# Attention with row maxima: order of the splits, the turns and the max tiles, and single value products at the end

### What is the reference?

```python
x = x + 0.5 * ffn(layernorm(x))      # x + shared MLP + top-2 of 16 experts, I = 64
x = x + attn(layernorm(x))
x = x + 0.5 * ffn(layernorm(x))

def attn(x):                         # 16 heads of 8 channels
    q, k, v = split(x @ W_qkv + b_qkv)
    bias = slopes[:, None, None] * minimum(idx[None, :] - idx[:, None], 0)
    scores = einsum('bhtd,bhsd->bhts', q, k) / sqrt(8) + bias[None]
    w = softmax(scores, axis=-1)
    return (einsum('bhts,bhsd->bhtd', w, v) as rows) @ W_proj + b_proj
```

### Which lines change?

The row maxima of a group are split in front of both own tiles from group 2 on (for group 1, between the two), and group 0 spreads the heads before it rounds the last rows of keys. The maxima are turned one unit sooner in groups 0 to 3. Max tiles may be up to 18 instead of 14 units ahead of the scores, with a slope of 4/3 instead of 5/4. In the last group two value products are issued one by one, in its sixth and eighth unit, and not together in the eighth.

```diff
--- before.py
+++ after.py
@@ -196,8 +196,8 @@
 
 PAIR = 2
 UNITS = GH * TPS // PAIR
-LEAD = 14
-TURN_AT = {0: 7, 1: 6}
+LEAD = 18
+TURN_AT = {0: 6, 1: 5, 2: 2, 3: 2}
 TURN_LATER = 3
 THIRD = 2 * UNITS
 SLOTS = 4
@@ -628,21 +628,22 @@
                 minus_mean(norm2[1])
                 for G in range(LAST):
                     p, g = divmod(G, NG)
+                    if G >= 2 and G + 1 < LAST:
+                        split_maxima(G + 1)
                     if G == 2:
                         round_rows(1, 1)
                     if G == 3:
                         round_rows(1, 3)
                     if p == 0:
                         own_tile(g, 0)
-                    if 1 < G + 1 < LAST:
+                    if G < 2:
                         split_maxima(G + 1)
                     if p == 0:
                         own_tile(g, 1)
-                    if G == 0:
-                        split_maxima(1)
-                        round_rows(0, 3)
                     if G + 1 < LAST:
                         heads_less_top(G + 1)
+                    if G == 0:
+                        round_rows(0, 3)
                     if G == 1:
                         round_rows(1, 0)
                     if G == 2:
@@ -1419,7 +1420,7 @@
                         if k > 0:
                             scores(u)
 
-                        ahead = min(u + LEAD + 1, 11 + 5 * u // 4, LAST * SLABS_TILES)
+                        ahead = min(u + LEAD + 1, 11 + 4 * u // 3, LAST * SLABS_TILES)
                         for b in range(done, ahead):
                             tile(b)
                         done = max(done, ahead)
@@ -1437,9 +1438,13 @@
                             values(1)
                         if k == TURN_AT.get(G, TURN_LATER) and G + 1 < LAST:
                             turn_maxima(G + 1)
-                        if k % 4 == 3 and u > 3:
+                        if k % 4 == 3 and 3 < u < LAST * UNITS - 1:
                             pv(u // 2 - 3)
                             pv(u // 2 - 2)
+                        if u == LAST * UNITS - 3:
+                            pv(LAST * TPS - 4)
+                        if u == LAST * UNITS - 1:
+                            pv(LAST * TPS - 3)
                         if k == 6 and G > 0:
                             turn_sums(G - 1)
                 for w in range(LAST * TPS - 2, LAST * TPS):
```

### What did one profiled run look like?

The page is one execution under the profiler, slowest core; times in us unless marked ns, Lnnn a source line. Parts: engine busy times, 40 slices in busy tenths (PEclk is TensorE's granted clock), DMA queues, the critical chain, the costliest instruction groups (busy, mean ns, idle before and its releaser), DMA issues.

```text
span 164.5 us, 2732 instructions; the slowest of 8 cores (161.0 to 164.5 us)
## 1 busy us (share of the span) xinstructions
PE 144.8 (88%) x848; PEld 93.0 (56%) x848; DVE 104.3 (63%) x296; ACT 90.8 (55%) x192; POOL 87.8 (53%) x144
## 2 busy tenths in 40 slices
PE   6959998999999999979988969698989698788982
PEld 2238656767766767645555546364645344558871
DVE  3358769698395666999667749367768211248871
ACT  3044596427528545948666536356666685504750
POOL 8170799598983678449535693912341510010770
PEclk9999999999999999999999999869999999999999
DMA  4999940000000252520212120000000000000000
GB/s 60 223 279 335 301 114 4 0 0 0 2 0 0 56 141 64 128 66 0 68 37 59 31 65 4 0 2 0 0 4 0 2 0 4 0 0 0 4 0 32
DMA packets 5661, 8.57 MB, mean 52 GB/s; under 512 B 816, under 2 KB 3312, under 8 KB 5520
## 3 DMA queue, kind: packets, MB, share of 16 engines
q1 hardware_dynamic: 5504, 8.33, 18.9%
q10 hardware_dynamic: 144, 0.08, 0.5%
HBM read 5.92 MB, written 0.13 MB: 37 GB/s over the span
## 4 chain that ended last, share of the span: by engine, by line
PE 52%; ACT 8%; DVE 7%; POOL 5%; issue 4%; POOLq 1%; DVEq 0%; ACTq 0%
PE psum L1372 10%; PE psum L1129 9%; PE psum L1313 7%; PE psum L1191 6%; PE psum L1352 6%; ACT probs L758 4%; DVE top L986 3%; PE psum L1210 2%; PE psum L1173 2%; PE psum L1384 2%; ACT x_n L674 2%; PE psum L1325 2%; POOL probs L559 2%; PE psum L1348 1%; DVE hidden L940 1%
## 5 line engine op out<-in xcount | busy, mean ns | idle before, releaser
L758 ACT ACTIVATE probs<-psum 128x512 f32<-128x512 f32 x64 | 35.3, 603 | 19.9 <-PE psum L1352 13.5
L434 POOL TENSOR_TENSOR hidden_low<-hidden,hidden_high 128x512 fp32r<-128x512 f32 (+3 forms) x25 | 28.9, 1157 | 15.9 <-ACT hidden_high L704 15.6
L986 DVE TENSOR_REDUCE top<-psum 128x1 f32<-128x512 f32 x32 | 21.0, 686 | 11.3 <-PE psum L1313 11.3
L1313 PE MATMUL psum<-k_rows,q_heads 128*128 128x512 f32 x64 | 26.5, 427 | 0.0
L993 DVE CUSTOM_DVE_ANT_0 silu<-psum,decay 128x512 f32<-128x512 f32 x32 | 20.3, 687 | 5.5 <-PE psum L1313 5.5
L704 ACT ACTIVATE hidden_high<-hidden 128x512 fp32r<-128x512 f32 (+3 forms) x27 | 14.9, 556 | 11.8 <-DVE hidden L940 11.8
L1352 PE MATMUL psum<-q_heads,k_rows 128*128 128x512 f32 x48 | 20.5, 458 | 0.5 <-ACT probs L758 0.3
L1129 PE MATMUL psum<-xT_high,w_gate_up_high 128*128 128x512 f32 (+1 forms) x51 | 19.7, 386 | 0.6 <-DVE w_gate_up_low L414 0.4
L940 DVE TENSOR_TENSOR hidden<-gated,psum 128x512 f32<-128x512 f32 (+1 forms) x24 | 14.2, 597 | 8.3 <-PE psum L1173 6.5
L528 POOL CAST q_heads<-q_turned 32x256 fp32r<-32x256 f32 x36 | 14.2, 396 | 9.1 <-ACT q_turned L751 6.7
L1129 PE MATMUL psum<-xT_low,w_gate_up_high 128*128 128x512 f32 (+1 forms) x51 | 18.2, 357 | 0.0
(11 more groups left out here) (135 smaller groups left out, 257.6 us busy)
## 6 DMA issues: line engine op xcount, KB each, us to landing
decay_exp<-in_decay_exp_dram SPq DMA_DIRECT2D x1, 1024.0 KB, 12.2
decay<-in_decay_dram SPq DMA_DIRECT2D x4, 256.0 KB, 7.5
raw_rows<-keys_high SPq DMA_DIRECT2D x8, 128.0 KB, 2.7
x<-in_x_dram SPq DMA_DIRECT2D x2, 256.0 KB, 7.2
probs<-in_down_dram SPq DMA_DIRECT2D x1, 512.0 KB, 7.4
probs<-in_gate_up_dram SPq DMA_DIRECT2D x1, 512.0 KB, 8.4
q_all<-in_q_all_dram SPq DMA_DIRECT2D x1, 512.0 KB, 9.0
raw_rows<-keys_low SPq DMA_DIRECT2D x4, 128.0 KB, 2.7
```

The lines of the kernel that those rows point to most:

```text
L434: eng.tensor_tensor(hid_parts[1][n % RING][rows, 0:F.width], hid[n % HID][rows, 0:F.width], hid_parts[0][n % RING][rows, 0:F.width].bitcas ...
L758: act.activation(probs[:, w % SLOTS, 2 * pair:2 * pair + 2], score_of(u).rearrange("p (j t) -> p j t", j=2), ACT.Exp).then_inc(exp_s, 1)
L986: dve.tensor_reduce(top[:, b:b + 1], tile_of(b), AX_X, ALU.max).then_inc(tile_free_s, 1)
L1313: pe.matmul(tile_of(b), q_heads[:, g, j, i * P:(i + 1) * P], k_rows[:, g, at:at + SLAB], start=True, stop=True).then_inc(tile_s, 1)
```

### What were the times without the change?

| | us |
|---|---|
| median of 3 runs | 165.21 |
| lowest and highest | 164.51, 168.46 |
| the profiled execution's own time | 166.35 |
| its span, slowest core (core 4) | 164.5 |
| spans of the other seven cores | 161.0 to 161.6 |
| TensorE busy in that span | 144.8 (88%) |
| VectorE, ScalarE, GpSimd busy | 104.3, 90.8, 87.8 |

### What was expected?

TensorE was taken to bound the attention, idling mostly ahead of the turns of the maxima. Terms of -5.3, -0.6, -0.4 and +0.4 us summed to -5.9 us, 165.2 to 159.3 us, range 157.0 to 162.0.

### Did it help?

The kernel now needs 3.7% less time.

The changed kernel takes 159.0 us (median of 4 runs, 158.9 to 161.79), the kernel before 165.26 us in the same comparison. The ratio is 0.9634, with a 95% interval of 0.9592 to 0.9676: 6.3 us less at the medians. The forecast was 159.3 us.

What follows compares the result with a forecast made beforehand.

Steps and rivals of the forecast that it cites:

- The main cause: Attention, TensorE: five turns of the maxima wait for GpSimd's split, 5.3 us together; the change should remove these waits.
- The two causes behind the waits: Turns of maxima: groups 3 and 4 wait behind GpSimd's own tile of 1.27 us, later groups for max tiles issued late.
- the maxima were there: Groups 3 and 4: the maxima were ready, but GpSimd was in an own tile of 1.27 us and split only afterwards.
- that term: Five turns of the maxima on TensorE: their waits for GpSimd's split go, -5.3 us.
- the cost of the moved tiles: Four max tiles of 0.23 us each fill TensorE-bound units; the units they leave can't shrink as much: +0.4 us.
- The sooner turns: Early attention: turning group 2's maxima a unit sooner frees the sums behind them, -0.6 us.
- The single value products: Last group: one value product leaves the closing run of 1.91 us for a unit where TensorE has time, -0.4 us.
- The sum: Whole kernel: all terms together give -5.9 us, from 165.2 to 159.3 us.
- The clock: Slowest core: only 0.66 of the clock for 5 us behind such waits; about 1.7 us may go with them.
- The low end of the range: Whole kernel: 157.0 us, which allows for the slowest core's clock loss of about 1.7 us going too.
- The feared other side: Attention: VectorE and ScalarE lose catch-up time, tiles block TensorE on buffers, scores wait for heads: 166 us; slower, chance 0.02.

### Why was the prediction right in its sum, and where it was wrong?

**The main cause.** The kernel is faster because five turns of the maxima on TensorE (for groups 3 to 7) no longer wait for GpSimd's split. The kernel before lost 5.3 us of idle time there; in the changed one TensorE is busy in all of 20 us in the middle of the attention. The new order on GpSimd and the longer, steeper lead, put into the kernel before without the rest, shorten the stretch from the first scores to the last turn of the sums from 65.61 to 59.80 us, 5.8 of the 6.4 us by which the whole change shortens it.

**The two causes behind the waits: right, but not one for each group.** The prediction held that two turns (groups 3 and 4) wait behind an own tile on GpSimd, with the maxima there, and three for a max tile issued too late. With the order alone 1.93 us went, with the lead alone 2.44 us, and with the lead alone those two turns still waited 1.52 and 1.63 us. What it had wrong is "the maxima were there": the two groups had both causes, one behind the other. With the order alone they still wait 0.71 and 0.62 us, and in the kernel before VectorE's merge for group 4 ended 0.14 us after the own tile had started. Hence the two edits bring 1.4 us more together than apart.

**The size of that term: too small.** The sum took 5.3 us, the idle time ahead of the five turns in the trace of the kernel before, and gave back 0.4 us for four max tiles that move into busier units, 4.9 us net. Measured were 5.8 us. Most of the 0.9 us is lost overlap: from the start of the product ahead of a turn to the start of the turn it is 7.4 us in total before and 1.5 us with the two edits, 5.9 us less, since the product behind a wait also loses its overlap with the one ahead (for group 5, 0.78 us from start to start for 0.61 us idle). The rest is the cost of the moved tiles. All but 0.1 us of the 5.9 us reached the stretch, so this cost, with all else that the edits did outside these five places, was 0.1 and not 0.4 us.

**The sooner turns: too small, and half of it not seen.** The prediction took 0.6 us, the wait of TensorE's turn of the first group's sums, and put it down to turning group 2's maxima sooner. With the turns back at the old units the stretch is 1.1 us longer, 1.0 us of it before the turn of the first sums. Turning group 2's maxima sooner is worth about 0.5 us of it; the turn's own wait shrank from 0.57 to 0.27 us only. The other 0.55 us is a term that the sum lacked: group 1's maxima, turned sooner, have their heads ready for the first scores, which otherwise wait 0.31 us. That wait is not in the kernel before; the longer lead brought it. For groups 3 and 4 the sooner turn is worth nothing.

**The single value products: the wrong sign.** The prediction moved one value product of the last group out of the closing run of products into "a unit in which TensorE has time" and took 0.4 us for it. It costs 0.5 to 0.6 us: with the two products together again in the last group's eighth unit the stretch falls from 59.22 to 58.65 us. The step that failed is the free time. TensorE does idle 0.56 us close by, at the turn of the sums one unit later, but because ScalarE still has to copy the sums of the group before out of the very bank that the product has to write. The product waits 0.89 us for it and holds up the last two scores. Put behind that turn of the sums it doesn't wait, but delays the last scores, and ScalarE with them, 0.61 us; that is still 0.3 us worse than the two together.

**The sum.** Two terms too small by 0.9 and 0.5 us and one wrong by about 1.0 us the other way nearly cancel: 5.9 us forecast, 6.4 us on the stretch, 6.3 us at the medians. The main path was right; that the time was met within 0.3 us is luck in the sizes.

**The clock.** The prediction left room for 1.7 us more if a fall of one core's clock to a mean of 0.66 for 5 us, behind two of these waits, went with them. It did cost that core about 1.5 us (9.01 us between two turns, 7.53 us on a core at full clock). Whether the waits caused it stays open: with the value products together again and no such waits, a core had a mean of 0.66 between 10 and 20 us, where the change does nothing. The low end of the range was not needed.

**The feared other side** (VectorE or ScalarE can't keep up, TensorE blocks on the banks of the tiles, heads come late) came only in small: the heads' wait of 0.31 us, which the sooner turn removes. No max tile's product waits for VectorE in the changed kernel; only weight loads for these tiles do, 1.5 us in total against 1.6 before. VectorE was busy 4.92 of 5 us in one window; how much further ahead the tiles could go was not tried.

### What carries over to other kernels?

An engine's queue is in order: with the longer lead alone GpSimd sat idle for 3.19 us ahead of an own tile, while the split behind it had its maxima for over 2 us of that. So ask of each short operation for which the bottleneck waits both when its input is ready and what stands ahead of it in its queue; where both are late, either edit alone shows only part of the gain. Idle time on the bottleneck is free for other work only if that work needs nothing that the idle engine itself is waiting for: look up who ends the wait, and whether it is the same buffer. When a wait in a stream of matmuls is priced, take the distance from start to start on either side, not the idle time alone.

### What was not expected of the hardware?

Which core is the slowest has little to do with the change. In the profiled execution of the changed kernel core 1 is 2.6 us longer than core 3, and is so before its first norm: the first load of x landed 2.6 us later there. VectorE's first statistics, core 1 and then core 3:

```profile
6.76 0.87 DVE L870 BATCH_NORM_STATS2 stats<-x 128x6 f32<-128x128 f32 x4 [4.22 <-DMA x<-in_x_dram]
```

```profile
4.18 0.87 DVE L870 BATCH_NORM_STATS2 stats<-x 128x6 f32<-128x128 f32 x4 [1.64 <-DMA x<-in_x_dram]
```

The difference of 2.58 us is still there at the first scores (73.68 against 71.10 us) and at the last turn of the sums (132.90 against 130.31 us). In the profiled execution of the kernel before it is core 4 whose load lands late, at 6.28 us against 4.05 to 4.84 us. In most of the other executions, of which only the spans are known, one to three cores are longer by about as much.
